# Attention products in two 12-bit halves, with two context buffers in place of three

**Profile.** How to read it: one execution, slowest core, us unless ns; L and a number is a source line. 1 busy time by engine, 2 the same in 40 slices (tenths; PEclk the granted TensorE clock), 3 DMA queues, 4 the chain that set the end, 5 groups by cost and what they waited for, 6 DMA issues and landing times.

```text
span 621.1 us, 8165 instructions
## 1 busy us (share of the span) xinstructions
PE 596.2 (96%) x3240; PEld 384.1 (62%) x3240; DVE 392.7 (63%) x690; ACT 194.9 (31%) x391; POOL 56.2 (9%) x147
## 2 busy tenths in 40 slices
PE   2978999999999999999999999999999999999997
PEld 2967946955964974884894795555655444444442
DVE  4666635685684775766767668678675773773533
ACT  2635513522531541550451452323322130220000
POOL 2010010022013003004004002021000000000000
PEclk9978999999999999999999999999999999999999
DMA  8999858139719808907920664989552795692311
GB/s 237 279 284 249 272 191 279 56 114 282 199 62 301 229 3 294 261 40 240 257 98 18 212 270 135 228 290 221 191 156 60 220 288 153 158 219 84 95 56 39
DMA packets 42361, 113.65 MB, mean 183 GB/s; under 512 B 21250, under 2 KB 21250, under 8 KB 32986
## 3 DMA queue, kind: packets, MB, share of 16 engines
q1 hardware_dynamic: 21716, 85.18, 45.6%
q0 software_dynamic: 3968, 23.76, 12.5%
q10 hardware_dynamic: 16640, 4.20, 4.0%
HBM read 89.26 MB, written 19.66 MB: 175 GB/s over the span
## 4 chain that ended last, share of the span: by engine, by line
PE 85%; DMA 7%; DVE 5%; POOL 1%; ACT 1%; issue 1%; SPq 0%; DVEq 0%; POOLq 0%
PE pv L847 20%; PE pv L898 18%; PE S L828 13%; PE T L785 9%; PE S L898 9%; PE S L830 7%; PE pv L785 6%; DMA xa<-in_x 4%; DMA xres<-in_x 3%; DVE stats L549 2%; PE T L871 1%; DVE xres L587 1%; DVE rows L598 1%; PE S L911 1%; PE pv L911 1%
## 5 line engine op out<-in xcount | busy, mean ns | idle before, releaser
L847 PE MATMUL pv<-raw,pT 128*100 128x512 f32 (+1 forms) x384 | 170.5, 594 | 2.5 <-ACT pT L459 2.5
L828 PE MATMUL S<-khi,qT 128*100 128x362 f32 x512 | 143.0, 361 | 1.8 <-ACT khi L444 1.8
L847 PEld LDWEIGHTS pv<-raw,pT 128*100 128x100 f32 (+1 forms) x384 | 61.8, 167 | 88.9 <-issue 85.1
L898 PE MATMUL pv<-raw 128*128 128x512 f16 x448 | 98.5, 379 | 0.0
L830 PE MATMUL S<-klo,qT 128*100 128x362 f32 x256 | 85.9, 336 | 4.6 <-DVE klo L695 4.5
L695 DVE TENSOR_TENSOR klo<-T,khi 128x361 fp32r<-128x361 f32 x128 | 67.5, 533 | 31.7 <-ACT khi L444 31.3
L695 DVE TENSOR_TENSOR klo<-pv,khi 128x361 fp32r<-128x361 f32 x128 | 67.5, 533 | 30.5 <-ACT khi L444 30.5
L444 ACT ACTIVATE khi<-T 128x361 fp32r<-128x361 f32 x128 | 59.8, 473 | 64.3 <-PE T L785 64.2
L898 PEld LDWEIGHTS pv<-raw 128*128 128x128 f16 x448 | 43.5, 98 | 52.5 <-issue 1.7
L444 ACT ACTIVATE khi<-pv 128x361 fp32r<-128x361 f32 x128 | 59.8, 475 | 39.0 <-PE pv L785 39.0
L828 PEld LDWEIGHTS S<-khi,qT 128*100 128x100 f32 x512 | 69.7, 170 | 2.1 <-ACT E L451 2.0
(11 more groups left out here) (83 smaller groups left out, 468.0 us busy)
## 6 DMA issues: line engine op xcount, KB each, us to landing
raw<-in_ctx SPq DMA_DIRECT2D x28, 1024.0 KB, 15.9
raw<-in_L_ffn_qweight SPq DMA_DIRECT2D x16, 768.0 KB, 6.8
raw<-in_ctx SPq DMA_DIRECT2D x14, 840.0 KB, 17.1
x_scratch<-xres POOLq DMA_DIRECT2D x8, 800.0 KB, 13.6
rows_scratch<-rows POOLq DMA_DIRECT2D x8, 800.0 KB, 11.4
raw<-x_scratch SPq DMA_DIRECT2D x24, 256.0 KB, 4.2
out_y<-raw SPq DMA_DIRECT2D x24, 256.0 KB, 2.5
xres<-in_x POOLq DMA_DIRECT2D x7, 800.0 KB, 7.4
```

Of the source, the lines that this page charges most:

```text
L828: pe.matmul(S[0:R, g, 0:MW], qT[:, h, c, :], khi[:, slot, :], start=(c == 0 and h == 0), stop=False)
L847: last = pe.matmul(pv[n][0:R, :], pT[0:ROWS[t], t, :], raw[0:ROWS[t], b % 3, t, n * 512:(n + 1) * 512], start=(t == 0), stop=(t == NT - 1))
L898: last = pe.matmul(ACC[j % NA][0:r, :], xT[m][:, h, c, :], WT[nb % 2][:, c, :], start=(c == 0 and h == 0), stop=(c == CH - 1 and h == 1))
```

**Timings so far.**

| | before |
|---|---|
| time, median of 2 runs | 630.4 us (622.64 to 638.15) |
| the profiled execution: its time | 622.9 us |
| its span in the profile | 621.1 us |
| TensorE (PE) busy | 596.2 us, 96% |
| VectorE (DVE) busy | 392.7 us, 63% |
| ScalarE (ACT) busy | 194.9 us, 31% |
| GpSimd (POOL) busy | 56.2 us, 9% |
| HBM read and written | 89.26 + 19.66 MB, 175 GB/s |
| share of the chain that ended last: PE, DMA, DVE | 85%, 7%, 5% |

**Task.**

```
x = x + tanh(g_xattn) * attn(layernorm(x), ctx)      # a = q @ ctx.T; softmax(a) @ ctx
x = x + tanh(g_ffn) * (layernorm(x) @ W.T + bias)    # W[n,k] = (six_bits(qweight) - zero[n]) * scale[n]
```

**Modification.** Five of the six context tiles (0 to 4) are split: ScalarE copies a tile to `vhi`, GpSimd writes `vlo = raw - vhi`. The probabilities of these tiles are split alike, into `ph`. `attend` adds three products for them, `phi vhi + phi vlo + plo vhi`, and keeps plain f32 for tile 5; its order of tiles is 0, 1, 2, 5, 3, 4. The halves live in a ring of three pairs. The context has two buffers, and a tile's buffer is loaded again once its halves are written. Both layer normalizations move from VectorE to ScalarE (`scale * x + shift`, the row sum taken beside it), in place in two `xres` buffers; GpSimd computes the shift. Its large loads and stores go to SyncE's queue. The constants of the linear layer, its x1 and output tiles lie where the halves were (`late`). The order of work around the last two attentions is changed with it.

```diff
+    HALVED = 5
+    PAIRS = 3
+    ORDER = [0, 1, 2, 5, 3, 4]
...
-        raw = sb("raw", [P, 3, NT, D])
+        raw = sb("raw", [P, 2, NT, D])
...
-        xres = sb("xres", [P, D])
-        rows = sb("rows", [P, D])
+        xres = [sb(f"xres{k}", [P, D]) for k in range(2)]
...
-        pT = sb("pT", [P, NT, R])
+        ph = sb("ph", [P, 2, HALVED, R], F32R)
+        pT = sb("pT", [P, R])
...
+        with ExitStack() as attention:
+            vhi, vlo = (attention.enter_context(nc.sbuf_tensor(name, [P, PAIRS, D], F32R)) for name in ("vhi", "vlo"))
+        late = sb("late", [P, 2 * PAIRS, D])
...
+            def used(b, t):
+                if t < HALVED:
+                    sp.wait_ge(s_vlo, b * HALVED + t + 1)
+                    if b == 0:
+                        sp.wait_ge(s_scores, 1)
+                else:
+                    sp.wait_ge(s_pvt, b + 1)
...
+            for b in range(2, B):
+                next_x(b)
+                if b >= 3:
+                    x1_out(b - 3)
+                for t in range(3):
+                    used(b - 2, t)
                     load_ctx(b, t)
+                if b >= 4:
+                    next_xres(b - 2)
+                for t in (3, 5, 4):
+                    used(b - 2, t)
+                    load_ctx(b, t)
+                if b >= 3:
+                    rows_out(b - 3)
...
+            sp.wait_ge(s_pv, B * NCH)
+            sp.dma_start(scB, wscale.rearrange("n o -> (n o)").partition_broadcast(P)).then_inc(s_scB, 16)
+            sp.dma_start(bB, wbias.partition_broadcast(P)).then_inc(s_bB, 16)
+            sp.dma_start(cB, wzero.rearrange("n o -> (n o)").partition_broadcast(P)).then_inc(s_cB, 16)
             load_rows(4)
...
             for j in range(4):
                 load_x1(j)
+            x1_out(LAST)
+            load_w(RT + 2)
+            rows_out(LAST)
             load_w(RT + 3)
             load_rows(5)
...
+            def context_lo(b, t):
+                r = ROWS[t]
+                pool.wait_ge(s_vhi, b * HALVED + t + 1)
+                k = (b * HALVED + t) % PAIRS
+                pool.tensor_tensor(vlo[0:r, k, :], raw[0:r, b % 2, t, :], vhi[0:r, k, :].bitcast(F32),
+                                   ALU.subtract).then_inc(s_vlo, 1)
...
             for i in range(B):
                 if i + 2 < B:
-                    next_x(i + 2)
+                    rstd(0, i + 2)
+                for t in range(PAIRS, HALVED):
+                    context_lo(i, t)
                 if i >= 1:
-                    x1_out(i - 1)
                     rstd(1, i - 1)
-                if i + 2 < B:
-                    rstd(0, i + 2)
+                if i < LAST:
+                    for t in range(PAIRS):
+                        context_lo(i + 1, t)
                 if i >= 1:
-                    next_xres(i)
-                    rows_out(i - 1)
                     rs_out(i - 1)
...
+            def context_hi(b, t):
+                n = b * HALVED + t
+                if n >= PAIRS:
+                    was, tile = divmod(n - PAIRS, HALVED)
+                    if tile == ORDER[-1]:
+                        act.wait_ge(s_pv, was * NCH + NCH)
+                    else:
+                        act.wait_ge(s_vused, was * (HALVED - 1) + tile + 1)
+                act.activation(vhi[0:ROWS[t], n % PAIRS, :], raw[0:ROWS[t], b % 2, t, :], ACT.Copy).then_inc(s_vhi, 1)
+
+            def ln1_norm(b):
+                act.wait_ge(s_rstd[0], b + 1)
+                act.activation(xa[0:R, :], xa[0:R, :], ACT.Identity, bias=shift[0:R, 0:1], scale=mr[0:R, 0, 1:2]).then_inc(s_q, 1)
...
-            for i in range(B):
-                if i < LAST:
-                    context(i + 1)
-                    probs(i)
-                    exps(i + 1)
+            for i in range(LAST):
+                keys_hi(i + 1, {6: lambda: context_hi(i, 2)} if i >= 1 else {})
+                probs(i)
+                exps(i + 1)
+                if i + 2 < B:
+                    ln1_norm(i + 2)
+                context_hi(i, 3)
+                context_hi(i, 4)
+                context_hi(i + 1, 0)
                 if i + 2 < B:
                     queries(i + 2)
+                else:
+                    rows_hi(0, 0)
+                    rows_hi(0, 1)
+                context_hi(i + 1, 1)
+                if i >= 1:
+                    ln2_norm(i - 1)
...
             def attend(b, between={}):
+                for o, t in enumerate(ORDER):
...
+                    if t < HALVED:
+                        if o == 0 or t == PAIRS:
+                            pe.wait_ge(s_phi, 2 * b + (1 if o == 0 else 2))
+                        pe.wait_ge(s_vlo, b * HALVED + t + 1)
+                        k = (b * HALVED + t) % PAIRS
+                        for a, (p, v) in enumerate(((0, vhi), (0, vlo), (1, vhi))):
...
+                            for n in range(NCH):
...
+                                last = pe.matmul(pv[n][0:R, :], ph[0:r, p, t, :], v[0:r, k, n * 512:(n + 1) * 512],
+                                                 start=(first and a == 0), stop=(final and a == 2))
...
-                scores(i + 1)
-                probs(i)
+                scores(i + 1, {2 * CH: lambda: probs(i)})
```

More of the change, by code:

```diff
@@ L119, in flamingo_block @@
         NA = len(ACC)
-        s_raw = [[sem(f"s_raw{p}{t}") for t in range(NT)] for p in range(3)]
+        s_raw = [[sem(f"s_raw{p}{t}") for t in range(NT)] for p in range(2)]
         s_first = [[sem(f"s_first{g}{c}") for c in range(NCH)] for g in range(2)]
         s_xa0 = [sem(f"s_xa0{c}") for c in range(NCH)]
-        s_xa1 = sem("s_xa1")
         s_xa = sem("s_xa")
-        s_xres0 = sem("s_xres0")
-        s_xres = sem("s_xres")
+        s_xres = [sem(f"s_xres{k}") for k in range(2)]
         s_gate = sem("s_gate")
@@ L162, in flamingo_block @@
         s_q = sem("s_q")
-        s_mid = sem("s_mid")
+        s_shift = sem("s_shift")
+        s_phi = sem("s_phi")
+        s_vhi = sem("s_vhi")
+        s_vlo = sem("s_vlo")
+        s_vused = sem("s_vused")
         s_rows = sem("s_rows")
@@ L201, in flamingo_block @@
                 fill("S", i + 1, 2 * CH)
-            fill("P", i, 2)
+                fill("P", i, 2)
             if i + 2 < B:
@@ L206, in flamingo_block @@
                 fill("x", 0, 4)
-                fill("x", 1, 4)
-                fill("W", 0, 2)
-        fill("W", 1, 2)
+                fill("P", LAST, 2)
+        for n in range(2):
+            fill("W", n, 2)
+        fill("x", 1, 4)
+        for n in range(2, RT):
+            fill("W", n, 2)
         fill("x", 2, 4)
-        for n in range(2, RT + 1):
+        for m, n in ((3, RT), (4, RT + 1)):
+            fill("x", m, 2)
             fill("W", n, 2)
[L213 to L216, removed]
+            fill("x", m, 2, 2)
         fill("W", RT + 2, 2)
@@ L226, in w_tiles_after @@
         def w_tiles_after(nb, m):
-            return [(nb + 1) * RT + m] if nb >= 1 and nb + 1 < NB and m < RT else []
+            if nb == 0 or nb + 1 == NB:
+                return []
+            return [(nb + 1) * RT + k for k in range(RT) if m == max(0, k - 1)]
         def batches_for(m):
@@ L303, in _ @@
             load_rows(0)
+            x1_out(LAST - 2)
+            used(LAST - 1, 0)
+            load_w(0)
+            next_xres(LAST - 1)
+            used(LAST - 1, 1)
+            used(LAST - 1, 3)
+            load_w(1)
+            rows_out(LAST - 2)
+            load_w(2)
             load_rows(1)
-            for n in range(2):
-                sp.wait_ge(s_pvt, (LAST - 1) * (NT - 1) + n + 1)
-                load_w(n)
+            used(LAST, 2)
             load_rows(2)
-            load_w(2)
+            next_xres(LAST)
+            x1_out(LAST - 1)
             load_w(3)
+            load_w(RT)
             load_rows(3)
-            load_w(RT)
+            rows_out(LAST - 1)
             load_w(RT + 1)
+            sp.wait_ge(s_pv, B * NCH)
+            sp.dma_start(scB, wscale.rearrange("n o -> (n o)").partition_broadcast(P)).then_inc(s_scB, 16)
+            sp.dma_start(bB, wbias.partition_broadcast(P)).then_inc(s_bB, 16)
+            sp.dma_start(cB, wzero.rearrange("n o -> (n o)").partition_broadcast(P)).then_inc(s_cB, 16)
             load_rows(4)
-            load_w(RT + 2)
             sp.wait_ge(s_rsout, 16 * LAST)
@@ L382, in next_x @@
[L382 to L389, removed]
+                pool.wait_ge(s_nt, q * 4 + 3)
+                pool.tensor_tensor(mr[0:R, k, 1:2], y0, c, ALU.mult).then_inc(s_nt, 1)
+                pool.wait_ge(s_nt, q * 4 + 4)
@@ L397, in rows_out @@
[L397 to L404, removed]
+                if i >= 1:
+                    pool.wait_ge(s_rsout, 16 * i)
+                pool.dma_start(rs_dram[i * R:(i + 1) * R, :], rneg[0:R, i % 2:i % 2 + 1]).then_inc(s_rsout, 16)
@@ L406, in _ @@
             rstd(0, 0)
             rstd(0, 1)
+            pool.wait_ge(s_q, NCH + 1)
+            for t in range(PAIRS):
```

(122 more changed lines are left out.)

232 lines of the change are left out of this document (112 added, 120 removed).

**Effect.** Slower: a run takes 1.9% more time than it did.

The changed kernel takes 638.5 us (median of 11 runs, 630.3 to 643.0), the kernel before 625.4 us (10 runs beside them): a ratio of 1.0186, 95% interval 1.0132 to 1.0240. It is slower, by some 12 us, which is clear of the noise; whether it is by more than 2% the interval leaves open. The forecast was 602 us.

What follows compares the result with a forecast made beforehand. The prediction took TensorE to bound the kernel where the change acts; 622.9 us, less 34 for cheaper products, plus 14 for waits and loads, gave about 603. It predicted 602 us, range 586 to 620.

Steps and rivals of the forecast that it cites:

- TensorE bounds the kernel where the products are: One batch of the middle: TensorE busy 48.08 of 48.90 us, ScalarE 17.38 and GpSimd 7.41 us before the change.
- a pass in 12-bit halves costs what an fp16 pass does: Context products on TensorE: 0.216 us a matmul, a tile 2.59 us, 0.85 us less; 34 us less over 40 tiles.
- little of it would be lost in the middle: Middle batches: tiles four and five wait for a free pair; 1 us of waits per batch, 6 us in all.
- the last two attentions lose 4 us: Last two attentions, directly following each other: ten subtractions on GpSimd nearly fill the time, costing 4 us.
- the loads after the last attention in one queue cost 4 us: After the last attention: constants, x1 and weights all load in one queue, costing 4 us.
- The way it had named to end slower: GpSimd subtractions at three times VectorE's rate or more: 49 us per batch, kernel 625 to 640; slower by over 2%: 0.10.

**Why the prediction was wrong.**

The main cause of the slowdown: two orders of work that came with the change make TensorE wait outside the products. The change puts the statistics of batch 2's x among the context chunks of batch 1 on VectorE, which there waits 7.9 us for an x that lands behind the context loads (issued at 45.66 us, landed 25.4 us later). And in the linear layer's second block it unpacks two weight tiles ahead of the first output, so that the next weight load, behind that output's store, is issued 15.4 us into the block and not 10.5, and the last DMA transfer that transposes a weight tile for the third block lands late. TensorE idles 6.6 and 9.4 us for them. With the weight tiles in their old order and the statistics moved to the last four chunks, and nothing else touched, the kernel took 615.1 us beside 621.7 us of the kernel before, ratio 0.9897 (0.9842 to 0.9953), where the changed kernel has 1.0186 (1.0132 to 1.0240). With the weight order alone put back it had 1.0052 (1.0002 to 1.0101), with the statistics alone moved 1.0049 (1.0010 to 1.0088). One part stays open: the last of these transfers was issued only 2.4 us later in the block than with both orders mended (31.2 against 28.8), but took 22.5 us to land, where the longest then takes 10.5. That this comes with the order is shown, why it takes so long is not.

The forecast was 602 us, in 586 to 620, and it priced the products and their helpers. Step by step:

- That TensorE bounds the kernel where the products are: right. It is busy 45.59 of 46.35 us in a batch of the middle, and GpSimd (27.65 us, where 35 had been counted) and ScalarE (31.06, as counted) fit beside it.
- That a pass in 12-bit halves costs what an fp16 pass does, 0.216 us: a little off. It takes 0.231 us, a tile 2.78 and not 2.59 us, and saves 0.66 us where 0.85 were counted: 27 us over 40 tiles instead of 34.
- That little of it would be lost in the middle: about right. The six batches took 278.4 us in place of 295.5, 17.1 us less, of 20 that 30 tiles would save. So some 3 us were lost where 6 had been allowed.
- That the last two attentions lose 4 us: the mis-sized term. They lost some 20: 63.0 us, where 51.8 less 6.6 for ten cheaper tiles and less 1.9 for two groups of transposes that moved to the first block would be 43. One wait there, 12.3 us, was misread altogether: GpSimd's subtraction was counted as time on GpSimd, but it stopped VectorE. The second weight tile's unpacking took 16.7 us instead of 2.1. How long the stretch is depends on more than that: with the last batch's subtractions on VectorE the wait went and three others came, and with the last batch in plain f32, the two orders mended and a reordered queue the stretch fell to 54.0 us, with 615.8 us for the kernel, no measurable gain over 618.6 without the plain f32. What would settle it, loads of weights and rows early enough, was not tried.
- That the loads after the last attention in one queue cost 4 us: the first block took 8.1 us longer, of which 1.9 are the moved transposes, so at most 6.2 are the loads'; with the two orders mended the block took 3.8 us longer, so at most 1.9.
- What failed most is a step that was missing. The forecast summed the change where it acts on the products and took the rest, the order of statistics at the start and of weight tiles in the linear layer, as unchanged. Both are in the whole diff, in a few lines that the excerpt leaves out, and cost 5.6 us at the start and 11.1 us at the third block in the profiled execution, together nearly all that the six batches in the middle earned.
- The way it had named to end slower, a subtraction of 8.3 us or more on GpSimd that sets the pace, did not happen: 4.6 us.

**What to carry to other kernels.**

Where one engine is busy 96% of the time, a change that makes its work cheaper is worth what the other engines' orders leave of it: read each moved line of a diff for what its engine will wait for at that place, above all a wait for a load put in the middle of a loop that feeds the bottleneck, and a piece of work put ahead of an output whose store stands ahead of a load in a queue. A helper moved to GpSimd is to be priced also by what VectorE does beside it.

**What the runs showed of the hardware.**

VectorE and GpSimd held each other up for whole instructions. A contiguous 16-bit operation of 0.28 us on VectorE took 9.45 us and ended 0.17 us after the second of two subtractions on GpSimd, though it is recorded as begun 0.33 us before the first; with no subtraction beside it, it took 0.28 us again. The Trainium skill, SBUF — State Buffer, section "Who interferes with whom", says that such an operation and one of GpSimd can contend for a shared pair of ports, that whoever issues first holds it for the whole instruction, and that the other "fully blocks". The trace agrees on the blocking; here, though, VectorE waited for two instructions of GpSimd and not for one. The same section of the Trainium skill also says that an operation of VectorE with at most one SBUF input, outside its two-port modes, does not contend. The unpacking's first operations, with strided input at 0.50 us for 512 elements, were slowed beside the subtractions too, to 1.70 us for one and 5.69 for three, which no experiment here takes apart.

In the other direction, with the last batch's subtractions on VectorE, a one-column operation of GpSimd of 0.22 us took 6.19 us across two of them and the unpacking between, and three others, of 0.19 to 0.57 us alone, took 2.0 to 2.6 us.

A wait of TensorE cost more than its length. After 12.3 idle us the granted clock was 0.55 (406.40 to 412.90), near its lower level of 1.2 GHz, and the next four-matmul groups took 1.9 to 2.0 us in place of 1.1. After 6.6 idle us it was 0.50 (72.20 to 77.20), and taking away that wait brought the first attention forward by 9.7 us.
